# Criss-cross attention on one core: three products instead of four between value and probability pairs

## The chip, the cores and the metric

The kernel runs on one core of a Trainium2 chip. The metric is device microseconds (us) of one execution, the median of several runs. The engines are PE (TensorE matmul; PEld is its weight load), DVE (VectorE), ACT (ScalarE), POOL (GpSimd) and SP (SyncE, which here only issues DMAs).

## The reference

The input x has 8 images of 512 channels and 96 x 96 pixels. q and k are 64-channel projections of x, v is a 512-channel projection. Each pixel attends to the 96 pixels of its column and the 96 of its row:

```python
eH = einsum('bchw,bcpw->bhwp', q, k)      # own column; the pixel itself is masked
eW = einsum('bchw,bchp->bhwp', q, k)      # own row
att = softmax(concatenate([eH, eW], axis=3), axis=3)
outH = einsum('bcpw,bhwp->bchw', v, att[..., :H])
outW = einsum('bchp,bhwp->bchw', v, att[..., H:])
return gamma * (outH + outW) + x
```

All tensors are f32. The kernel gets more precision out of narrower matmuls by splitting a number into a high and a low part (a "pair") and adding products of the parts in PSUM.

## The kernel before, in words

The work is one loop over the 8 images (called image 0 to 7 here). Within an image the stages follow one another, with little overlap between one image and the next:

- **Projections.** 36 blocks of 256 pixels. ACT and DVE split x into fp32r pairs (L467, L664), PE multiplies with three products for each pair of pairs (`three_products`, L861 to L868: high by high, high by low, low by high). v is written to DRAM as f16 pairs, pixel by pixel (L475, L672, the stores of L324). The low part of q and k goes through POOL (L422, L423). Row scores and their exponentials run between the blocks.
- **Column scores** (L939 to L943), with DVE for the maxima and ACT for the exponentials, and then a short joint softmax step (L776 to L801).
- **Attention of channel tile 0, "normalise"** (`attend(0, o, normalise=True)`, L960 to L990, called from L996). It runs over the 24 groups of 4 columns, then over the 24 groups of 4 rows. For each group POOL multiplies the exponentials by their factor (L449), PE transposes the result, four transposes of 96 x 96 f32 (L957), ACT writes the high f16 part (L549) and DVE the low one (L806), and PE multiplies 4 strips of v pairs with 4 strips of probability pairs (L986). DVE adds the PSUM bank to the accumulator of the tile (L841). The transposes run two groups ahead (`AHEAD`), through four PSUM banks; the products use four other banks. In the row half ACT also adds the bias to finished strips (L559) and issues their stores (L563).
- **Attention of channel tiles 1 to 3** (`attend(t, o)`, called from L999), with the probability pairs kept on chip: for each of 3 tiles x 2 directions x 24 groups only the products (L986) and the add (L827). For these and for tile 0, v comes back from DRAM.

In the attention of one image SP issues 96 loads of v pairs (L384), 384 KB each, which is two groups of 4 strips with 96 x 8 pieces of 512 bytes. There are six buffers `v_in`; a load into one of them waits until PE has done the second group that used it before (`o_mm`, L383), and nothing else on SP comes between, so the loads are in order. ACT issues the accumulator loads of the next tile (L589) and the output stores (L563) on its own queue. PE takes a group when its v is there (`v_loaded`, L978), when the add that used its PSUM bank four groups ago is done (`acc_added`, L980), and for tile 0 when DVE has written its low part (`p_ready`, L976). The next image starts on PE when ACT has finished the last strip of tile 3 (L559), issued its store and converted the first block of x (L467).

The lines that matter most, the four products of one strip:

```python
for a in range(2):
    v = v_in[u][:, half * G + g, a, :]
    for c in range(2):
        last = nc.tensor.matmul(
            dst[:, g, :], v, parts[o][:, h * G + g, c, :],
            start=(a == 0 and c == 0), stop=(a == 1 and c == 1),
        )
```

Of the kernel before, what the change touches and what calls it, by code (L numbers as in the profile page):

```python
# [24 lines left out]
def criss_cross_attention(nc, x, wqkT, wvT, bqk, bv, gamma, out):  # L25
# [29 lines left out]
    G = 4  # L55
# [32 lines left out]
    def place(name, shape, dt, at=None):  # L88

        size = 1  # L90
        for n in shape[1:]:
            size *= n
        size *= 2 if dt in (BF16, F16) else 4
        where = base[0] if at is None else at
        t = nc.alloc_sbuf_tensor_at(name, shape, dt, offset=where)
        if at is None:
            step = 64 if size >= 64 else 32
            base[0] += (size + step - 1) // step * step
        return t, where
# [14 lines left out]
    parts = {  # L114
        o: prob[o][:, :, :].bitcast(F16).rearrange("p s (a q) -> p s a q", a=2) for o in (ROW, COL)
    }
# [38 lines left out]
    v_in = [place(f"v_in{u}", [L, VS, 2, P], F16)[0] for u in range(2)]  # L155
# [40 lines left out]
    with ExitStack() as ctx:  # L196
# [657 lines left out]
        def _(pe):  # L854
# [15 lines left out]
            with pe.Fori(0, B) as b:  # L870
# [80 lines left out]
                def transpose_group(n, u):  # L951

                    pe.wait_ge(e_grp_ready, n + 1)

                    pe.wait_ge(p_ready, n + 1)
                    for g in range(G):
                        last = nc.tensor.transpose(strip_bank[4 + u][:, g, :], e_grp[u][:, g, :], ident[:, :])  # L957
                    last.then_inc(pT_ready, 1)

                def attend(t, o, normalise=False):  # L960


                    n3 = ((b * CT + t) * 2 + (1 - o)) * NV
                    grp = (b * 2 + 1 - o) * NG
                    if normalise:
                        for h in range(AHEAD):
                            transpose_group(grp + h, h % U)
                    for load in range(NV * VU):
                        i, u = divmod(load, VU)
                        for half in range(2):  # L970
                            h = load * 2 + half
                            if normalise:
                                if h + AHEAD < NG:
                                    transpose_group(grp + h + AHEAD, (h + AHEAD) % U)

                                pe.wait_ge(p_ready, grp + h + 1 + U)  # L976
                            if half == 0:
                                pe.wait_ge(v_loaded[u], (n3 + i) * 16 + 16)  # L978

                            pe.wait_ge(acc_added, n3 * (2 * VU) + h + 1)  # L980
                            dst = out_bank[h % 4]
                            for g in range(G):
                                for a in range(2):
                                    v = v_in[u][:, half * G + g, a, :]
                                    for c in range(2):
                                        last = nc.tensor.matmul(  # L986
                                            dst[:, g, :], v, parts[o][:, h * G + g, c, :],
                                            start=(a == 0 and c == 0), stop=(a == 1 and c == 1),
                                        )
                            last.then_inc(o_mm, 1)  # L990


# [2 lines left out]
                for o in (COL, ROW):  # L995
                    attend(0, o, normalise=True)  # L996
                with pe.Fori(1, CT) as t:
                    for o in (COL, ROW):
                        attend(t, o)  # L999
# [23 lines left out]
```

## Time and profile before

| | |
|---|---|
| time, median of 3 runs | 4702.74 us (4691.79 to 4703.69) |
| span of the profiled execution | 4713.9 us |
| PE, PEld, DVE, ACT, POOL busy | 84%, 75%, 66%, 39%, 15% of the span |
| L986, the products of the attention | 24576 of the 39768 matmuls |
| mean granted TensorE clock | 0.86 of 2.4 GHz |
| DMA | 1109.71 MB, mean 235 GB/s |

The span runs from the first to the last instruction of one execution under the profiler. It is the only time that is known of that execution, and it is 11 us above the median of the runs. Times of the trace are counted from the start of the span. "Releaser" is what ended an engine's idle time. The DMA share of a stretch is the busy time of packets over 16 DMA engines, and can come out above 1 where packets overlap. PE is given as busy while a matmul is in flight, so for the pace of matmuls the starts of successive ones are compared.

### The profile page before, as it was taken

The numbers are of one execution on the slowest core, as the hardware profiler recorded it, in microseconds if no ns is written. First come the engines' busy times: TensorE is split into PE (matmuls) and PEld (weight loads), VectorE is DVE, ScalarE is ACT, GpSimd is POOL, SyncE is SP. The second block draws the span as 40 slices with busy tenths as digits, with TensorE's granted clock in tenths as the row PEclk, the third lists the DMA queues.
The fourth block names the chain that finished last, engine by engine and source line by source line (L and its number), as shares of the span: only waits on it lengthen the run. The fifth ranks groups of instructions, "written<-read, shape, count | busy, mean of one in ns | idle before, by whom it ended". The sixth has DMA issues, their size and how long they took to land.

```text
span 4713.9 us, 122493 instructions
## 1 busy us (share of the span) xinstructions
PE 3955.7 (84%) x39768; PEld 3541.7 (75%) x39768; DVE 3102.6 (66%) x4349; ACT 1839.5 (39%) x3947; POOL 706.6 (15%) x979
## 2 busy tenths in 40 slices
PE   3997689976899778997789977898778987799777
PEld 3887678866788667886778867787677877778777
DVE  6667566675676755767557676576765667667676
ACT  1554135541355313553145521455314543245432
POOL 0113001130011301113011130111301103011120
PEclk9997789977898878988799777897878978799687
DMA  8765987669875797757977489775897758977599
GB/s 265 231 207 197 290 244 229 196 212 297 244 227 176 237 299 235 229 156 256 290 240 230 146 265 290 234 230 157 264 289 230 230 166 256 294 232 228 179 256 284
DMA packets 1130201, 1109.71 MB, mean 235 GB/s; under 512 B 48528, under 2 KB 979856, under 8 KB 1127824
## 3 DMA queue, kind: packets, MB, share of 16 engines
q1 hardware_dynamic: 1044624, 803.63, 60.7%
q10 hardware_dynamic: 85248, 302.03, 17.7%
q8 instruction: 166, 2.72, 0.2%
q14 instruction: 163, 1.34, 0.1%
HBM read 775.16 MB, written 301.99 MB: 229 GB/s over the span
## 4 chain that ended last, share of the span: by engine, by line
PE 53%; DMA 16%; DVE 9%; issue 8%; ACT 5%; SPq 5%; ACTq 1%; DVEq 0%; POOL 0%; POOLq 0%
DMA v_in<-v_pixel_major 15%; PE banks L865 11%; PE banks L986 11%; PE banks L867 11%; PE banks L866 11%; SPq L384 5%; PE banks L886 3%; PE banks L883 3%; DVE x_lo L664 2%; DVE acc L841 2%; PE banks L957 2%; ACT x_hi L467 1%; PE banks L891 1%; DVE nmax L721 1%; ACT prob_row L501 1%
## 5 line engine op out<-in xcount | busy, mean ns | idle before, releaser
L827 DVE SCALAR_TENSOR_TENSOR acc<-banks,scales,acc 128x384 f32 x1152 | 863.0, 782 | 546.9 <-PE banks L986 527.6
L865 PE MATMUL banks<-wv_hi,x_hi 128*128 128x512 f32 x2304 | 923.4, 401 | 150.7 <-DVE x_lo L664 150.4
L866 PE MATMUL banks<-wv_lo,x_hi 128*128 128x512 f32 x2304 | 906.0, 393 | 0.0
L867 PE MATMUL banks<-wv_hi,x_lo 128*128 128x512 f32 x2304 | 904.4, 393 | 0.0
L986 PE MATMUL banks<-prob_col,v_in 96*128 96x96 f16 x12288 | 701.1, 225 | 226.8 <-DMA v_in<-v_pixel_major 164.0
L986 PEld LDWEIGHTS banks<-prob_col,v_in 96*128 96x128 f16 x12288 | 650.5, 109 | 277.4 <-issue 204.8
L986 PE MATMUL banks<-prob_row,v_in 96*128 96x96 f16 x12288 | 713.7, 227 | 169.6 <-DMA v_in<-v_pixel_major 127.5
L986 PEld LDWEIGHTS banks<-prob_row,v_in 96*128 96x128 f16 x12288 | 663.6, 110 | 212.8 <-issue 110.3
L559 ACT ACTIVATE acc<-acc,gbv_col (+1 forms) x384 | 358.6, 934 | 1150.4 <-DVE acc L827 1112.9
L664 DVE TENSOR_TENSOR x_lo<-x_raw,x_hi 128x1024 fp32r<-128x1024 f32 x288 | 396.5, 1379 | 480.1 <-ACT x_hi L467 479.9
L422 POOL TENSOR_TENSOR q_low<-qk_f,q_both 64x256 f32 x288 | 193.6, 672 | 3069.6 <-ACT k_hi L484 3047.9
L865 PEld LDWEIGHTS banks<-wv_hi,x_hi 128*128 128x128 f32 x2304 | 437.8, 190 | 249.5 <-issue 166.4
L672 DVE SCALAR_TENSOR_TENSOR v_out<-banks,scales,v_out 128x512 f16<-128x512 f32 x576 | 422.8, 746 | 215.4 <-ACT v_out L475 215.1
L475 ACT ACTIVATE v_out<-banks,scales 128x512 f16<-128x512 f32 x576 | 385.6, 685 | 375.5 <-PE banks L867 374.7
L867 PEld LDWEIGHTS banks<-wv_hi,x_lo 128*128 128x128 f32 x2304 | 436.7, 190 | 93.3
L866 PEld LDWEIGHTS banks<-wv_lo,x_hi 128*128 128x128 f32 x2304 | 438.1, 190 | 81.3
L883 PE MATMUL banks<-k_hi,q_both 128*96 (+1 forms) x1536 | 340.3, 279 | 42.9 <-POOL k_lo L423 24.5
L467 ACT CAST x_hi<-x_raw 128x1024 fp32r<-128x1024 f32 x288 | 301.5, 1049 | 186.8 <-DMA x_raw<-x 150.3
L624 DVE TENSOR_REDUCE xmax_blk<-x_next 128x1024 f32 (+1 forms) x288 | 348.4, 1210 | 0.0
L886 PE MATMUL banks<-k_lo,q_both 128*96 (+1 forms) x1536 | 339.3, 278 | 0.0
L866 PE MATMUL banks<-x_lo,wqk_hi 128*128 128x256 f32 x1152 | 326.5, 283 | 0.0
L867 PE MATMUL banks<-x_hi,wqk_lo 128*128 128x256 f32 x1152 | 326.3, 283 | 0.0
(84 smaller groups left out, 4766.3 us busy)
## 6 DMA issues: line engine op xcount, KB each, us to landing
v_in<-v_pixel_major SPq DMA_DIRECT2D x768, 384.0 KB, 8.6
x_raw<-x SPq DMA_DIRECT2D x288, 512.0 KB, 4.3
x_next<-x SPq DMA_DIRECT2D x288, 512.0 KB, 3.8
v_pixel_major<-v_out SPq DMA_DIRECT2D x576, 256.0 KB, 2.6
out<-acc ACTq DMA_DIRECT2D x384, 384.0 KB, 5.9
acc<-x ACTq DMA_DIRECT2D x16, 4608.0 KB, 19.3
acc<-x ACTq DMA_DIRECT2D x192, 384.0 KB, 8.9
x_first<-x SPq DMA_DIRECT2D x36, 512.0 KB, 7.5
```

The costliest lines, as they stand in the source:

```text
L467: nc.scalar.copy(x_hi[s][:, :, :], x_raw[s][:, :, :]).then_inc(x_hi_ready, 1)
L475: nc.scalar.activation(v_out[k][:, :, 0, :], bank[k][:, :].rearrange("p (t c) -> p t c", t=CT), ACT.Copy, scale=scales[:, SCALE_V:SCALE_V ...
L559: nc.scalar.activation(acc[k][:, px], acc[k][:, px], ACT.Identity, bias=gbv_col[:, t:t + 1]).then_inc(bias_added, 1)
L664: nc.vector.tensor_tensor(x_lo[s][:, :, :], x_raw[s][:, :, :], x_hi[s][:, :, :].bitcast(F32), ALU.subtract).then_inc(x_split, 1)
L672: nc.vector.scalar_tensor_tensor(out=v_out[k][:, :, 1, :], in0=bank[k][:, :].rearrange("p (t c) -> p t c", t=CT), scalar=scales[:, SCALE_V ...
L827: nc.vector.scalar_tensor_tensor(out=a, in0=out_bank[m % 4], scalar=scales[:, O_FACTOR:O_FACTOR + 1], in1=a, op0=ALU.mult, op1=ALU.add,).t ...
L865: nc.tensor.matmul(dst, s_hi, m_hi, start=(t == 0), stop=False)
L866: nc.tensor.matmul(dst, s_hi, m_lo, start=False, stop=False)
L867: last = nc.tensor.matmul(dst, s_lo, m_hi, start=False, stop=(t == CT - 1))
L883: nc.tensor.matmul(dst[:, g, :], q[:, strip, :], k_h[:, strip, :], start=(o == ROW or g == 0), stop=False)
L886: last = nc.tensor.matmul(dst[:, g, :], q[:, strip, :], k_l[:, strip, :], start=False, stop=(o == ROW))
L986: last = nc.tensor.matmul(dst[:, g, :], v, parts[o][:, h * G + g, c, :], start=(a == 0 and c == 0), stop=(a == 1 and c == 1),)
```

## The change

Of the four products for each strip, low v by low probability is left out. The three that stay are high v by high probability, high v by low probability, and low v by high probability, in this order; the last carries the semaphore update. Nothing else is touched: loads, splits, transposes, adds and stores are as before. The result thus lacks the product of the two low parts.

```diff
                             dst = out_bank[h % 4]
                             for g in range(G):
-                                for a in range(2):
-                                    v = v_in[u][:, half * G + g, a, :]
-                                    for c in range(2):
-                                        last = nc.tensor.matmul(
-                                            dst[:, g, :], v, parts[o][:, h * G + g, c, :],
-                                            start=(a == 0 and c == 0), stop=(a == 1 and c == 1),
-                                        )
+                                v_hi, v_lo = v_in[u][:, half * G + g, 0, :], v_in[u][:, half * G + g, 1, :]
+                                p_hi, p_lo = parts[o][:, h * G + g, 0, :], parts[o][:, h * G + g, 1, :]
+                                nc.tensor.matmul(dst[:, g, :], v_hi, p_hi, start=True, stop=False)
+                                nc.tensor.matmul(dst[:, g, :], v_hi, p_lo, start=False, stop=False)
+                                last = nc.tensor.matmul(dst[:, g, :], v_lo, p_hi, start=False, stop=True)
                             last.then_inc(o_mm, 1)
```

## Rows read from the trace of the kernel before

**Rows 1.** The page, costliest groups (line engine op, xcount | busy, mean ns | idle, releaser).
```profile
L986 PE MATMUL banks<-prob_col,v_in 96*128 96x96 f16 x12288 | 701.1, 225 | 226.8 <-DMA v_in<-v_pixel_major 164.0
L986 PE MATMUL banks<-prob_row,v_in 96*128 96x96 f16 x12288 | 713.7, 227 | 169.6 <-DMA v_in<-v_pixel_major 127.5
```

**Rows 2.** Busy time by stretch, image 1 (us; then clock, DMA share, GB/s).
```profile
652.90:970.20 317.30, 302.09 (x1706) 263.10 (x1706) 212.68 (x280) 163.28 (x396) 48.71 (x73) 0.91 0.62 196
985.00:1021.90 36.90, 33.69 (x492) 29.97 (x492) 33.04 (x49) 12.89 (x27) 22.97 (x29) 0.85 0.58 184
1021.90:1050.20 28.30, 25.85 (x489) 24.11 (x490) 24.85 (x49) 18.52 (x33) 15.34 (x19) 1.00 0.90 281
1050.20:1226.10 175.90, 130.97 (x2288) 124.39 (x2285) 107.58 (x144) 33.67 (x36) 0.00 (x0) 0.77 1.11 297
```

**Rows 3.** Who waited for whom, the same stretch of tiles 1 to 3 (us, times, longest).
```profile
SPq L384 <- PE banks L986: 13.1, 18, 1.5
...
PE banks L986 <- DMA v_in<-v_pixel_major: 33.7, 17, 7.2
```

**Rows 4.** Timeline of PE, image 1, first column groups (start us, us, instruction).
```profile
988.61 0.84 PE L957 MATMUL banks<-ident,e_grp 96*96 96x96 f32 x4
989.25 1.49 PE L986 MATMUL banks<-prob_col,v_in 96*128 96x96 f16 x16
990.53 0.84 PE L957 MATMUL banks<-ident,e_grp 96*96 96x96 f32 x4
991.16 1.49 PE L986 MATMUL banks<-prob_col,v_in 96*128 96x96 f16 x16
```

**Rows 5.** Timeline of DVE, image 1, middle of the column groups.
```profile
1008.05 0.73 DVE L806 SCALAR_TENSOR_TENSOR prob_col<-banks,prob_col 96x384 f16<-96x384 f32 x1
1008.52 1.12 DVE L841 SCALAR_TENSOR_TENSOR acc<-banks,scales,acc 128x384 f32<-128x384 f32 x1
1009.34 0.74 DVE L806 SCALAR_TENSOR_TENSOR prob_col<-banks,prob_col 96x384 f16<-96x384 f32 x1
1009.80 1.15 DVE L841 SCALAR_TENSOR_TENSOR acc<-banks,scales,acc 128x384 f32<-128x384 f32 x1
```

**Rows 6.** Stretch of the column groups, images 0 and 4 (columns as in rows 2).
```profile
403.20:438.40 35.20, 31.71 (x492) 27.43 (x492) 32.36 (x49) 12.88 (x27) 22.98 (x29) 0.91 0.61 194
2726.10:2763.80 37.70, 34.83 (x492) 31.46 (x492) 33.10 (x49) 12.91 (x27) 22.99 (x29) 0.81 0.54 170
```

**Rows 7.** Timeline of PE, image 1, from the columns to the rows.
```profile
1019.46 0.85 PE L986 MATMUL banks<-prob_col,v_in 96*128 96x96 f16 x16 [0.48 <-DVE prob_col L806]
1020.14 1.16 PE L957 MATMUL banks<-ident,e_grp 96*96 96x96 f32 x12
1022.63 0.85 PE L986 MATMUL banks<-prob_row,v_in 96*128 96x96 f16 x16 [1.32 <-DVE prob_row L806]
...
1023.65 0.84 PE L986 MATMUL banks<-prob_row,v_in 96*128 96x96 f16 x16
```

**Rows 8.** Timeline of ACT, image 1, row groups: two successive bias additions.
```profile
1033.41 0.93 ACT L559 ACTIVATE acc<-acc,gbv_col 128x768 f32<-128x768 f32 x1
...
1035.71 0.93 ACT L559 ACTIVATE acc<-acc,gbv_col 128x768 f32<-128x768 f32 x1
```

**Rows 9.** Stretch of the row groups, images 2, 3 and 4 (columns as in rows 2).
```profile
1601.20:1629.40 28.20, 25.97 (x487) 24.09 (x488) 24.77 (x48) 18.49 (x32) 15.26 (x19) 1.00 0.87 279
2180.40:2211.50 31.10, 28.87 (x487) 27.15 (x488) 25.15 (x48) 18.50 (x32) 15.28 (x19) 0.89 0.81 250
2763.80:2793.60 29.80, 27.57 (x487) 25.68 (x488) 24.92 (x48) 18.38 (x32) 15.31 (x19) 0.94 0.83 264
```

**Rows 10.** Chain of waits, last loads of image 0, then of image 6.
```profile
641.27 2.74 PE banks L986 x32
644.08 2.75 PE banks L986 x32
...
4127.93 1.55 PE banks L986 x32
```

## The prediction

> **What bounds the kernel now.** I read the page first. It makes the products of the attention look like the place to save: L986 is 24576 matmuls with over 1400 us of busy time, a quarter of which would go. The same rows show some 400 us of idle time ahead of them, mostly ended by the landing of v [rows 1], so I cut an image into its stages (the view of busy time by stretch) and asked of each which wait ends last.
>
> Image 1 has four stretches that count [rows 2]. Projections and scores, 317.3 us, hold none of the matmuls concerned. Tile 0 takes 36.9 us for its 24 column groups and 28.3 us for its 24 row groups. Tiles 1 to 3 take 175.9 us, with a DMA share of 1.11 at 297 GB/s, while PE is busy 131.0 and DVE 107.6 of those 175.9 us. So three quarters of the removed matmuls (4608 of 6144) stand in a stretch that the DMA engines fill. The list of waits says the same: there PE waited 33.7 us for v, and SP waited for PE to free a buffer only 13.1 us in 18 waits [rows 3].
>
> **Tiles 1 to 3.** A load brings two groups, 32 matmuls, of which 8 go. At full clock (2.4 GHz) 16 matmuls start and end in 0.68 us, from 1019.46 to 1020.14 [rows 7], 43 ns each; at the lower level (1.2 GHz) 16 take 1.28 us, from 989.25 to 990.53 [rows 4], 80 ns each. PE then needs 1.03 to 1.92 us for a load in place of 1.37 to 2.56 us, and the stretch brings 72 loads in 175.9 us, one in 2.44 us. What is late next is the same as now, the next load. I take nothing for these matmuls, because DMA work covers them. If that cover were gone, the most that earlier buffers could bring is by SP's waits: 18 waits x 8 matmuls x 43 ns = 6.2 us an image, 50 us in all; at 80 ns 11.5 and 92 us. At the other end it is nothing, and I stay there, since the share of 1.11 leaves the DMA engines no room; a loss could only come through the clock, and at the lower level 72 x 1.92 = 138 us still fit into 175.9.
>
> **The end of an image.** Behind the last load lie its 32 matmuls, one add, one bias addition and the turn to the next image, all in series. In image 0 the last two loads' matmuls ran at the lower clock, 2.74 us each; in image 6 the last took 1.55 us, at full clock [rows 10]. Five of the eight images look like image 0 and three like image 6. With 24 matmuls, 2.74 becomes 2.06 us: 5 x 0.69 = 3.4 us gained. The three others save 0.39 us if the clock stays up and lose 0.5 if it falls, since PE has less to do while it waits for loads; I take nothing for them.
>
> **Tile 0, columns.** The first groups start at the lower clock. From 989.25 to 991.16 a group takes 1.91 us [rows 4]: 0.64 for four transposes, 1.28 for 16 matmuls. Here PE is never idle and sets the pace. Later, at full clock, DVE sets it: successive adds start 1.28 us apart, from 1008.52 to 1009.80, with the low part between them and no gap [rows 5], while PE's own work is 0.34 + 0.68 = 1.02 us. A matmul removed at full clock is therefore worth nothing in the columns. One removed at the lower clock brings a group from 1.91 to 0.64 + 12 x 0.08 = 1.60 us, still more than DVE's 1.28, so PE still sets the pace. How long the clock is low: image 0 has a granted clock of 0.91 over 35.2 us, image 4 one of 0.81 over 37.7 us [rows 6], that is 2 x 0.09 x 35.2 = 6.3 us and 14.3 us at half rate. The eight images average about 10.4 us. The two rows check the mechanism: 8.0 us more at the low clock cost 2.5 us, 0.31 us each, and 1 - 1.28/1.91 is 0.33. Of the 10.4 us some 2.4 hold only the first transposes. In 8.0 us PE does 5.0 groups instead of 4.2, and each of the 0.8 is one that DVE's pace of 1.28 us need not serve later: 1.0 us an image, 8.2 us in all.
>
> **From columns to rows.** The last column group's 16 matmuls, the first 12 transposes of the rows, ACT and DVE stand in series: PE idles 1.32 us for the low part at 1022.63 [rows 7]. Four matmuls less, at 43 ns, bring 0.17 us, 1.4 us over eight images.
>
> **Tile 0, rows.** At full clock PE's groups are 1.02 us apart, from 1022.63 to 1023.65 [rows 7]; later ACT sets the pace, with 2.30 us from one bias addition to the next, two groups [rows 8], 1.15 us for a group. Here the quarter brings nothing at full clock: DVE's pair of instructions takes about 1.0 us too. But the clock matters. In image 2 it is 1.00 throughout and the stretch takes 28.2 us. In images 3 and 4 it is 0.89 and 0.94, and the stretch takes 31.1 and 29.8 us [rows 9]: 6.8 and 3.6 us at half rate, for 2.9 and 1.6 us, 0.43 us each. In both the clock fell where PE passes from columns to rows and waits. In the other six the same wait stands, and the clock held. With a quarter of the matmuls gone around it, PE has less to do just there, so I expect the clock to fall in nearly all images, for 5 us as in the mean of the two. A group then takes 1.60 instead of 1.15 us: 0.28 us for each us, 1.4 an image, 11.2 us, against the 4.5 us that images 3 and 4 pay today. That is 6.7 us lost.
>
> The rule that speaks most against the change is in the Trainium skill, "TensorE: Matmul & The Clock Gate", section "Part 1: The HAM clock gate": the lower clock is the default state, and activity of PE releases it. The trace agrees, with 0.85 in the column stretch against 1.00 in the row stretch behind it [rows 2]. By that rule alone, matmuls taken from a stretch in which PE waits give back less than their time, or nothing.
>
> **The sum.** -3.4 (end of images) - 8.2 (columns) - 1.4 (passage) + 6.7 (rows) = -6.3 us. The span of the profiled execution is 4713.9 us, 11 above the median of the runs, and nothing in its trace says where the 11 went; I take the difference from the median: 4702.7 - 6.3, or **4696 us**. About 0.3%, 14 us, is what a measurement of this kernel can tell from no change.
>
> **The rivals.**
> - *The clock holds in the passage* (17%). Then the 6.7 us are not lost: 13 us gained, 4689 us; 4686 if images 3 and 4 recover too. For it: six of eight images hold it today. Against it: less work for PE in just that place.
> - *The DMA work sets the end from tile 0 on* (15%). What tile 0 gains is then lost again to a later wait for v, and only the ends of images count: 4699 us. For it: a DMA share of 0.90 in the row stretch. Against it: 0.58 in the column stretch [rows 2], so transfers can move up.
> - *Buffers matter* (8%). The DMA engines have room after all, and SP's 18 waits shorten by 8 matmuls each: 50 us more, 4646 us. For it: the waits exist [rows 3]. Against it: the DMA share of 1.11 [rows 2].
> - *The clock stays down in tile 0, slower* (10%). PE, with less work in each group, keeps the lower clock once it has it, through the row groups: 24 x 1.60 + 2.5 for the passage = 40.9 us in place of 28.3, 12.6 us an image, 101 in all, 4790 us. Against it: at the lower clock PE is the slowest engine and never waits, and in images 3 and 4 the clock that fell was up again within the same stretch [rows 9]. This decides from 8 us at the lower clock in the row groups of each image (8 x 8 x 0.28 = 18 us, which eats the 13 gained and the 4.5 that are paid today), and comes out over 0.3% slower from about 14 us.
>
> **How the numbers follow.** My forecast has 50%. Its range comes from the unknowns: 0 to 10 us of low clock in the rows (14 us either way) and some 5 us from the spread of the DMA stretch. The range of 4670 to 4714 takes in the first two rivals, half the way to the third, and leaves out the rest of the third and the fourth, 18%. Faster by over 0.3% (below 4688.6): the third rival, about half of the first, and the low tail of the forecast, 0.28. Slower (above 4716.8): the fourth, 0.10. The same: 0.62.
>
> **What would show it.** L986 with 18432 matmuls. The stretch of tiles 1 to 3 unchanged at 174 to 180 us, with a DMA share near 1.1 and more idle time of PE, and a lower mean clock there, near 0.65. Column groups 1.60 us apart at the lower clock and 1.28 at full clock; the column stretch about 1 us shorter. Row stretches of 29 to 30 us with a clock near 0.9 in most images. The last load's matmuls at 2.06 us. The prediction is wrong if the stretch of tiles 1 to 3 becomes shorter by more than 3 us an image, if the row stretch grows past 33 us, or if the projections move at all.

## The result, and the profile after

The changed kernel takes 4695.7 us (median of 20 runs, 4681.57 to 4712.02) against 4706.32 us (20 runs, 4691.79 to 4720.07) for the kernel before: a ratio of 0.9975, with a 95% interval of 0.9964 to 0.9986, or 7 to 17 us gained. The span of its profiled execution is 4690.1 us. L986 has become three lines, 985 to 987, of 6144 matmuls each.

The page, costliest groups; the products of the columns, which answer to the first of [rows 1]:

```profile
L985 PE MATMUL banks<-prob_col,v_in 96*128 96x96 f16 x3072 | 577.0, 240 | 271.2 <-DMA v_in<-v_pixel_major 206.0
L986 PE MATMUL banks<-prob_col,v_in 96*128 96x96 f16 x3072 | 576.3, 240 | 0.0
L987 PE MATMUL banks<-prob_col,v_in 96*128 96x96 f16 x3072 | 575.8, 240 | 0.0
```

Three times 3072 matmuls stand where 12288 stood. The mean of one went up, from 225 to 240 ns, because more of them ran at the lower clock, and PE's wait for v grew. The busy sums of these lines say little: matmuls in flight overlap. The stages of image 1, by busy time (us, then PE, PEld, DVE, ACT, POOL, clock, DMA share, GB/s), answer to [rows 2]:

```profile
649.30:966.70 317.40, 302.19 (x1706) 263.10 (x1706) 212.28 (x280) 163.27 (x397) 48.80 (x73) 0.91 0.62 196
...
981.10:1016.10 35.00, 28.43 (x396) 24.27 (x396) 32.40 (x49) 12.94 (x27) 23.06 (x29) 0.88 0.62 195
1016.10:1047.20 31.10, 27.45 (x393) 24.58 (x394) 25.13 (x50) 18.51 (x32) 15.25 (x19) 0.84 0.82 250
1047.20:1223.60 176.40, 119.50 (x1712) 110.85 (x1708) 107.48 (x144) 33.66 (x36) 0.00 (x0) 0.65 1.11 297
```

The columns are 1.9 us shorter, the rows 2.8 us longer at a clock of 0.84 instead of 1.00, and tiles 1 to 3 look as before in this image, at a clock of 0.65 instead of 0.77. The first column groups on PE, still at the lower clock, and two adds on DVE later on answer to [rows 4] and [rows 5]:

```profile
984.39 0.84 PE L957 MATMUL banks<-ident,e_grp 96*96 96x96 f32 x4
...
985.99 0.84 PE L957 MATMUL banks<-ident,e_grp 96*96 96x96 f32 x4
```

```profile
1008.15 1.04 DVE L841 SCALAR_TENSOR_TENSOR acc<-banks,scales,acc 128x384 f32<-128x384 f32 x1
...
1009.48 1.05 DVE L841 SCALAR_TENSOR_TENSOR acc<-banks,scales,acc 128x384 f32<-128x384 f32 x1
```

Groups are 1.60 us apart where they were 1.91, and adds at full clock 1.33 us apart, no faster than before (1.28).

As to tiles 1 to 3, one image is not enough: over the eight images they sum to 1391.6 us instead of 1410.0. These are single executions: the six profiled ones with three products and full loads there, whatever else they change, range from 1388.2 to 1405.9 us with a mean of 1395.0, and a kernel with four there, the first of the experiments below, has 1411.1. What changed in that stretch can be seen in the list of waits, which answers to [rows 3]:

```profile
SPq L384 <- PE banks L987: 5.4, 12, 1.2
...
PE banks L985 <- DMA v_in<-v_pixel_major: 52.5, 34, 7.3
```

PE waits longer for v, 52.5 us instead of 33.7, and SP waits less for PE, 5.4 us instead of 13.1. That PE's matmuls lay on the path can be seen in the chain of waits of the kernel before (the chain of work that ended last). In tiles 1 to 3 of image 1 it runs from a landing of v through PE's matmuls, which free buffers, to SP's next loads and their landing:

```profile
1161.45 9.48 DMA v_in<-v_pixel_major
1171.05 5.30 PE banks L986 x64
1176.47 6.26 PE banks L986 x96
1182.99 1.45 SPq L384
...
1191.31 7.88 DMA v_in<-v_pixel_major
```

PE's matmuls are 29.2% of the chain over this stretch; in the changed kernel they are 18.3%. The passage from columns to rows on PE, image 1, answers to [rows 7]:

```profile
1014.23 1.16 PE L957 MATMUL banks<-ident,e_grp 96*96 96x96 f32 x12
1016.84 0.26 PE L985 MATMUL banks<-prob_row,v_in 96*128 96x96 f16 x1 [1.45 <-DVE prob_row L806]
```

PE idles 1.45 us here, and the clock then fell. In the row stretch it is below 0.93 in seven of the eight images, of which these are images 2 and 3, to be read beside [rows 9]:

```profile
1597.80:1627.30 29.50, 25.35 (x393) 23.18 (x394) 24.93 (x49) 18.73 (x32) 15.13 (x19) 0.88 0.86 268
2174.20:2201.90 27.70, 23.01 (x395) 19.90 (x396) 24.74 (x49) 18.41 (x32) 15.13 (x19) 1.00 0.92 288
```

Only image 3 kept the full clock, and it is the quickest. Last, the end of image 0 in the chain of waits, which answers to [rows 10]:

```profile
640.54 0.26 PE banks L985
...
642.80 0.63 DVE acc L827
```

From the last load's first matmul to the start of the last add it is 2.26 us, where it was 646.98 - 644.08 = 2.90. All eight images now look like this one.

### The profile page after: what moved, and what is told of

Same layout as the page of the kernel before. It is cut to its first block, busy times and chain, and to the rows that moved or that the text cites. A ratio compares the mean times of both kernels' runs of the same rounds, so it can differ in the third digit from the quotient of the medians.

```text
span 4690.1 us, 110205 instructions
## 1 busy us (share of the span) xinstructions
PE 3825.1 (82%) x33624; PEld 3377.8 (72%) x33624; DVE 3100.2 (66%) x4349; ACT 1842.6 (39%) x3947; POOL 707.3 (15%) x979
## 4 chain that ended last, share of the span: by engine, by line
PE 48%; DMA 17%; issue 9%; SPq 9%; DVE 9%; ACT 6%; ACTq 2%; POOL 0%; DVEq 0%; POOLq 0%
DMA v_in<-v_pixel_major 15%; PE banks L865 12%; PE banks L866 11%; PE banks L867 11%; SPq L384 8%; PE banks L886 3%; PE banks L883 3%; PE banks L985 2%; DVE acc L841 2%; DVE x_lo L664 2%; PE banks L987 2%; PE banks L986 2%; ACT x_hi L467 1%; PE banks L957 1%; ACT acc L559 1%
## 5 line engine op out<-in xcount | busy, mean ns | idle before, releaser
L985 PE MATMUL banks<-prob_col,v_in 96*128 96x96 f16 x3072 | 577.0, 240 | 271.2 <-DMA v_in<-v_pixel_major 206.0
L985 PE MATMUL banks<-prob_row,v_in 96*128 96x96 f16 x3072 | 596.9, 245 | 235.7 <-DMA v_in<-v_pixel_major 187.9
L985 PEld LDWEIGHTS banks<-prob_col,v_in 96*128 96x128 f16 x3072 | 360.7, 117 | 334.0 <-issue 175.7
L986 PE MATMUL banks<-prob_row,v_in 96*128 96x96 f16 x3072 | 597.4, 245 | 0.0
L987 PE MATMUL banks<-prob_row,v_in 96*128 96x96 f16 x3072 | 597.1, 245 | 0.0
L985 PEld LDWEIGHTS banks<-prob_row,v_in 96*128 96x128 f16 x3072 | 368.9, 120 | 297.2 <-issue 151.3
L986 PE MATMUL banks<-prob_col,v_in 96*128 96x96 f16 x3072 | 576.3, 240 | 0.0
L987 PE MATMUL banks<-prob_col,v_in 96*128 96x96 f16 x3072 | 575.8, 240 | 0.0
L987 PEld LDWEIGHTS banks<-prob_row,v_in 96*128 96x128 f16 x3072 | 374.6, 122 | 0.0
```

The lines of the kernel that those rows point to most:

```text
L985: nc.tensor.matmul(dst[:, g, :], v_hi, p_hi, start=True, stop=False)
L986: nc.tensor.matmul(dst[:, g, :], v_hi, p_lo, start=False, stop=False)
L987: last = nc.tensor.matmul(dst[:, g, :], v_lo, p_hi, start=False, stop=True)
```

## The experiments

The ratios below are to the kernel before, run on the same chip. "Sum" is over the eight images of one profiled execution, from the first transpose of tile 0 to the last add of the columns, then of the rows, then of tile 3.

**Tile 0 alone, and tiles 1 to 3 alone.** The three products stand behind a condition and the four in the other case; the second kernel has `if not normalise`:

```diff
+                            if normalise:
...
+                                    last = nc.tensor.matmul(dst[:, g, :], v_lo, p_hi, start=False, stop=True)
+                            else:
...
```

> Three products in channel tile 0 alone, four in tiles 1 to 3, so the product of the low parts is left out in tile 0 only. Theory A (the DMA work covers tiles 1 to 3; only tile 0 and the end of an image answer): the columns gain some 10 us and the rows lose some 7 us over the eight images, in all -3 us against the kernel before, ratio 0.9993, and the stretch of tiles 1 to 3 stays at 1410 us in sum. Rival B (buffers that come free sooner shorten tiles 1 to 3): the same here, since tiles 1 to 3 are untouched; A and B part in the next run.

> Three products in tiles 1 to 3 alone, four in tile 0, so the product of the low parts is left out in three of four tiles. Theory A: only the last load's matmuls gain, -1.5 to -3.4 us in all, ratio 0.9993 to 0.9997. Rival B: the whole gain of the change and a little more comes from here, -10 to -18 us, ratio 0.996 to 0.998, and the stretch of tiles 1 to 3 sums to about 1390 us instead of 1410.

Tile 0 alone measured 0.9995 (0.9986 to 1.0004), -2 us, no change that can be told. Tiles 1 to 3 alone measured 0.9967 (0.9954 to 0.9980), -15.5 us, with an interval of -9 to -22. Its one profiled execution does not show this in the stretch itself: 1405.9 us in sum where rival B expected about 1390. That execution, at 4706.0 us, was the longest of the six, so the gain rests on the times and on the mean of the six sums above. The ends of images account for 1.5 of it: five last loads at 2.74 us and three at 1.53 became eight at 2.10. So about 14 us come from the stretch that theory A, the one of the prediction, had called covered. Rival B was right as to the place.

**One product instead of four**, a larger dose, in all tiles and then in tiles 1 to 3 alone:

```diff
-                                nc.tensor.matmul(dst[:, g, :], v_hi, p_hi, start=True, stop=False)
-                                nc.tensor.matmul(dst[:, g, :], v_hi, p_lo, start=False, stop=False)
-                                last = nc.tensor.matmul(dst[:, g, :], v_lo, p_hi, start=False, stop=True)
+                                last = nc.tensor.matmul(dst[:, g, :], v_hi, p_hi, start=True, stop=True)
```

> High v by high probability alone, one product of four, everywhere; the three products with a low part are left out. Theory A: in tile 0 PE needs 0.64 + 4 x 0.08 = 0.96 us a group even at the lower clock, less than DVE's 1.28 and ACT's 1.15, so the columns go to about 33 us and the rows to about 28 us an image whatever the clock does; the last load's matmuls go to 0.7 us; tiles 1 to 3 keep 174 to 176 us less that. In all about -28 (columns) -4 (rows) -12 (ends), -44 us, ratio 0.991. Rival B: tiles 1 to 3 shorten by three times what a quarter brought, -30 to -50 us more, ratio 0.981 to 0.985.

> One product (high by high) in tiles 1 to 3, four in tile 0; the three products with a low part are left out of three of four tiles. After the first runs theory A (tiles 1 to 3 do not answer) is in doubt: three products in these tiles alone measured a ratio of 0.9967. If PE's work there counts, this gives about -44 us (the stretch of tiles 1 to 3 with one product was 1365 us in sum against 1410), ratio 0.990 to 0.992, all of it in that stretch. If theory A holds and the first runs were scatter, only the ends of images gain, -12 us, ratio 0.9975.

In all tiles: 0.9865 (0.9844 to 0.9886), -64 us, between the two expectations. In tiles 1 to 3 alone: 0.9929 (0.9910 to 0.9948), -33 us, less than the -44 expected. Image 1 of the kernel with one product in all tiles, by stage:

```profile
975.70:1009.60 33.90, 29.10 (x204) 22.00 (x204) 31.89 (x49) 12.64 (x26) 22.84 (x29) 0.50 0.62 190
1009.60:1037.70 28.10, 23.10 (x193) 18.50 (x192) 24.70 (x50) 18.88 (x33) 15.30 (x19) 0.56 0.93 286
1037.70:1205.90 168.20, 58.90 (x565) 42.79 (x564) 101.63 (x144) 33.66 (x36) 0.00 (x0) 0.50 1.10 305
```

Columns and rows take 33.9 and 28.1 us with the clock near 0.5 throughout: with so little work PE is not the slowest engine even at 1.2 GHz, and the clock costs little. (The row stretch of three products took 27.7 us at full clock in image 3 above.) Tiles 1 to 3 need 168 us, at an unchanged DMA share of 1.10. In the kernel with one product in tiles 1 to 3 alone, some 10 of the 33 us are the ends of images: from the last load's first matmul to the start of the last add it is 1.19 us in all eight, where it was 2.45 on average. The other 23 are not.

**The moment at which a buffer comes free.** Three kernels. In the first, PE does one product, frees the buffer, and then does 24 matmuls for each load on probabilities alone into a bank nobody reads, so that its work is as before. The other two keep all four products and only let SP wait longer, in all tiles, before it loads into a buffer: two more groups (+ 4 for + 2, a whole load) or one (+ 3).

```diff
...
+                            last.then_inc(o_mm, 1)
+                            if not normalise and half == 1:
+                                for g in range(2 * G):
+                                    for _ in range(3):
+                                        nc.tensor.matmul(
+                                            bank[6][:, 0:L], prob16[o][:, h // 2 * 2 * G + g, 0:P],
+                                            parts[o][:, h // 2 * 2 * G + g, 1, :], start=True, stop=True,
                                         )
...
```

```diff
-                                    sp.wait_ge(o_mm, (n3 * VU + u) * 2 + 2)
+                                    sp.wait_ge(o_mm, (n3 * VU + u) * 2 + 4)
```

> As the run above, but behind the update that frees a buffer PE does 24 more matmuls for each load, of the same size, on probabilities alone, into a PSUM bank that nobody reads: as many matmuls as before the change, while each buffer comes free after 8 of them instead of 32. Theory B1 (a buffer that comes free sooner lets SP keep more loads in flight, and the DMA engines move more): most of the gain of the run above stays, ratio 0.991 to 0.994. Theory B2 (PE's reads of SBUF, or its work as such, slow the DMA): the gain goes, but for at most 12 us at the ends of images, ratio 0.9975 to 1.

> The kernel before with all four products, but a load into a buffer waits for one more load's two groups: five buffers are in use at a time instead of six. All work is the same. Theory B1: with one load less in flight of some five, tiles 1 to 3 get longer by 3 to 10%, +40 to +140 us, ratio 1.01 to 1.03. Theory B2, and theory A: nothing that can be told from no change, ratio 0.998 to 1.003.

> The kernel before with all four products, but a load into a buffer waits for one more group instead of one more load (two groups), which cost 29 us. All work is the same. Theory B1 (the moment at which buffers come free sets part of the time of tiles 1 to 3): a dose of one half, +10 to +20 us, ratio 1.002 to 1.004. Rival (a step: only the loss of a whole buffer counts): 0.999 to 1.001.

A load later measured 1.0061 (1.0048 to 1.0075), +29 us; a group later 1.0038 (1.0022 to 1.0054), +18 us. Both are clear of no change with all work the same, and tiles 1 to 3 sum to 1436.5 and 1422.7 us, so when a buffer comes free does set part of the time; the full dose cost less than expected, the half dose what was expected. The list of SP's waits for PE in tiles 1 to 3 of image 1, first a load later, then a group later:

```profile
SPq L384 <- PE banks L986: 58.5, 53, 2.9
```

```profile
SPq L384 <- PE banks L986: 43.4, 51, 1.9
```

and in tiles 1 to 3 of image 1 with one product, without and then with the spare matmuls:

```profile
SPq L384 <- PE banks L985: 0.4, 2, 0.2
```

```profile
SPq L386 <- PE banks L987: 1.2, 5, 0.4
```

Summed over eight images these waits were 101 us before, 30 after the change, 37 with three products in tiles 1 to 3 alone, 5 with one; 338 us with loads a group later and 504 with loads a load later. The times without the ends of images (and for the change without tile 0) go the same way within their scatter, in the same order: 0, -12, -14, -23, +18, +29 us. The price of a microsecond of wait is not the same both ways: about 0.2 us where waits were taken away by the change, 0.08 and 0.07 where they were added. The spare matmuls are less clear. That kernel measured 0.9955 (0.9942 to 0.9969), -21 us, of which 11 are the ends: 10 us remain of 23, between what B1 and B2 expected. SP's waits stay low (15 us in sum), but PE is late for the next load: in image 1 it waited for v 23 times, where it waited 58 times without the spare matmuls. Whether the lost 13 us are this lateness, PE's reads of SBUF, or in part scatter stays open.

**Half of v's bytes**, to see what does set the pace (`strips` is 8 in tile 0 and 4 in the others):

```diff
...
-                                        vT_load[o][b, tp * 2 + par, :, bass.ds((i * VU + u) * VS, VS), :],
...
+                                v_in[u][:, 0:strips, :, :].rearrange("p s a c -> p s (a c)"),
+                                vT_load[o][b, t, :, bass.ds((i * VU + u) * VS, strips), :],
...
```

> The changed kernel, but in tiles 1 to 3 each load brings only the first 4 of its 8 strips, so half of v's bytes are not read there and the products take stale strips from the buffer. If the DMA sets the pace of tiles 1 to 3, they go from 174 to about 120 us an image, where DVE's 48 x 3 adds of 0.78 us (112 us) become the bound: about 4260 us in all. If PE or DVE set it already, the time stays within 2% of 4696 us.

One run, 4327.4 us. Tiles 1 to 3 of image 1:

```profile
1008.70:1128.50 119.80, 95.60 (x1710) 84.06 (x1706) 101.60 (x144) 29.44 (x32) 0.00 (x0) 0.89 0.92 294
```

119.8 us, as expected, with DVE busy for 101.6 of them. So the loads do set most of the pace of that stretch when they are full. The total is 67 us above the expected 4260, most of it where one image turns to the next (93 us in sum instead of 39). In the chain of waits at the end of image 1, six bias additions of ACT (L562) and the issues of their stores stand there one behind the other, about 1.75 us each, where the kernel before and the changed kernel have one.

**The clock in the passage.** The changed kernel, with extra matmuls where PE waits:

```diff
...
+                                if o == COL and h >= NG - AHEAD:
+                                    fill(8)
+                                if o == ROW and h == 0:
+                                    fill(24)
                                 pe.wait_ge(p_ready, grp + h + 1 + U)
```

> The changed kernel with 40 small extra matmuls (96 x 32 by 96 x 96, bf16, into PSUM partitions that nobody uses): 8 before each of the last two column groups and 24 before the first row group, where PE waits. Theory C (the row stretch lost 7 us because PE had too little to do in the passage and the clock fell): the clock stays at 1.00 in the row stretch of most images, which goes back to about 28.3 us; -12 us against the changed kernel, ratio to the kernel before 0.995. Rival D (the rows became slower for another reason, the clock being a bystander): the row stretch stays at 29.8 us on average or grows by the extra matmuls, ratio 0.9975 or above.

0.9938 (0.9925 to 0.9950), a little better than the expected 0.995: quicker with more work. Row stretches of images 1 to 3:

```profile
1017.00:1044.60 27.60, 23.16 (x400) 19.97 (x397) 24.63 (x49) 18.40 (x32) 15.01 (x19) 1.00 0.91 285
1592.90:1620.60 27.70, 23.46 (x402) 20.08 (x400) 24.72 (x50) 18.41 (x32) 15.12 (x19) 1.00 0.92 285
2172.90:2200.60 27.70, 23.50 (x403) 20.12 (x401) 24.74 (x50) 18.40 (x32) 15.12 (x19) 1.00 0.92 286
```

The clock holds, and all eight are at 27.7 us, a sum of 221.5 instead of 238.6. Theory C stands; D falls.

**Without the passage, and with a warm start.** The first row groups' transposes and low parts move among the last column groups; then extra matmuls also fill PE's wait ahead of tile 0, 150 in one kernel and 230 in the last.

```diff
-                                if h + AHEAD < NG:
+                                if o == COL or h + AHEAD < NG:
                                     transpose_group(grp + h + AHEAD, (h + AHEAD) % U)
...
+                        elif o == COL:
+                            low_parts(ROW, h + AHEAD - NG, (h + AHEAD) % U)
...
+                for _ in range(150):
+                    nc.tensor.matmul(bank[7][L:P, 0:L], ident_bf[:, 0:P - L], diag_bf[:, 0, :], start=True, stop=True)
                 pe.wait_ge(factor_row_ready, b + 1)
```

> The changed kernel, with the first two row groups' transposes and low parts put among the last two column groups, as for all other groups, so that PE does not wait in the passage from columns to rows. Theory C (the clock falls where PE has too little to do): PE's waits of some 1.4 us and the 12 transposes in series go, and the clock stays at 1.00: about -2.5 us in the columns and rows and -1.4 us of low clock an image, -30 us against the changed kernel, ratio to the kernel before 0.991. Rival: DVE and ACT set the pace there anyway and the passage only moves; 0.9938 as with the extra matmuls, or worse.

> As the run above, and 150 small extra matmuls while PE waits for the softmax factors ahead of tile 0, so that the first column groups start at full clock. Theory C: the column stretch loses its part at the lower clock, 10 us an image at 0.19 us each, -13 to -15 us beyond the run above, ratio 0.988, with a clock near 1.00 in the columns and groups 1.30 us apart from the first. Rival: the clock falls again before the first group, because POOL's first product is late, and nothing comes of it; 0.991.

> As the run with 150 extra matmuls ahead of tile 0, with 230: those 150 ended 3.74 us before the first transposes, and the clock fell again in that gap. Theory C: with the gap filled the first column groups run at full clock, about 1.30 us apart; the column stretch sums to about 276 us instead of 289 and the ratio is 0.988 to 0.990. Rival (the column stretch is bound by DVE from the first add on, and the low clock there costs nothing once the rows run ahead): the column stretch stays at 287 to 290 us, ratio 0.992 to 0.994.

Without the passage: 0.9924 (0.9906 to 0.9942), near the expected 0.991, with row stretches of 25.9 us at full clock; the first row groups' transposes now stand in the column stretch, which is longer for it. With 150 extra matmuls: 0.9940 (0.9923 to 0.9957), nothing gained; the timeline of PE shows why, 3.74 us without work between them and the first transposes:

```profile
968.03 8.49 PE L996 MATMUL banks<-diag_bf,ident_bf 96*32 96x96 bf16 x150
980.26 2.45 PE L960 MATMUL banks<-ident,e_grp 96*96 96x96 f32 x12 [3.74 <-POOL e_grp L449]
```

and the clock, 1.00 from 973 to 979 us, was 0.50 from 979 to 989. With 230: 0.9894 (0.9877 to 0.9910), 4665.5 us, the quickest of all that compute the three products. Image 1, columns and rows:

```profile
980.70:1015.40 34.70, 27.41 (x430) 22.40 (x428) 33.17 (x51) 13.64 (x28) 24.91 (x31) 1.00 0.68 205
1015.40:1041.20 25.80, 21.89 (x359) 17.98 (x358) 23.53 (x47) 17.92 (x31) 13.31 (x17) 1.00 0.94 296
```

Five of the eight column stretches look like this one, three stayed at 36 us; in sum 281.5 us instead of 288.9, half of what was expected. DVE is busy for 33.2 of the 34.7 us, so PE's clock has little left to give here.

The versions with the three products beside one another (the sums are of one execution each):

| kernel | ratio (95%) | columns, rows, tiles 1 to 3 (sums, us) |
|---|---|---|
| before | 1 | 292.4, 231.5, 1410.0 |
| the change | 0.9975 (0.9964 to 0.9986) | 281.8, 238.6, 1391.6 |
| spare matmuls in the passage | 0.9938 (0.9925 to 0.9950) | 282.4, 221.5, 1393.6 |
| no passage | 0.9924 (0.9906 to 0.9942) | 288.9, 207.0, 1399.8 |
| no passage, 230 spare matmuls | 0.9894 (0.9877 to 0.9910) | 281.5, 207.1, 1390.8 |

## Why the prediction came out as it did

The time was forecast at 4696 us and the direction was right, but one step of the sum failed, and other errors made up for part of it. That the measured 4695.7 us lies so near is luck: the forecast started from 4702.7 us, 3.6 below the median of the 20 runs, and forecast 6.3 us of gain, where the medians differ by 10.6.

- **Tiles 1 to 3** ("I take nothing for these matmuls, because DMA work covers them"). This step failed. Three products there gain about 14 us without the ends of images, 1.8 us an image, which stays under the 3 us that the prediction had set as the sign of being wrong. Most of the pace is the loads', as half the loads showed, but a share of 1.11 did not mean that there was no room: the chain of waits ran through PE's matmuls, 101 us in sum of SP's waits for PE stood in that stretch, and the change took 70 of them. The working had a sign of it: at the lower clock four products need 2.56 us a load, a load came every 2.44 us, and the clock averaged 0.77 there [rows 2]. The later loads show that the moment of release counts; that it accounts for all of the 14 us is not shown, as the spare matmuls lost 13 of 23 us with SP's waits still low. The rival "buffers matter" had the place right with 8% and priced it at 50 us, 3 to 4 times too much: it counted every removed matmul behind a wait as time.
- **The columns and the passage**, forecast at -9.6 us. In the six profiled executions with four products in tile 0 the columns sum to 288.3 us on average (285.2 to 292.4), in the two with three products there (the change, and tile 0 alone) to 282.6: -5.7 us. The mechanism was right: groups at the lower clock are 1.60 us apart as forecast, and at full clock DVE's adds still set the pace. The size was too large, in part because the low-clock time of 10.4 us was read from one execution that had more of it than the other five (7.6 to 9.4 us).
- **The rows**, forecast at +6.7 us. 231.2 us on average in those six, 238.6 in each of the two: +7.4. The clock fell in seven of eight images, and the extra matmuls showed that the clock is the cause. The Trainium skill, "TensorE: Matmul & The Clock Gate", "Part 1: The HAM clock gate", has the lower clock as the default, which PE's activity releases; the row stretch of image 1 agrees, 0.84 with PE waiting in the passage and 1.00 with the wait filled. Tile 0 as a whole thus gave nothing, as its own run says.
- **The ends of images**, forecast at -3.4 us, came to -1.5: the three images that had ended at full clock now end at the lower one.
- Tile 0 (+1.7 by the means, -2.9 forecast) and the ends came out 6.5 us worse than forecast, tiles 1 to 3 14 us better: 7.5 us better in all, where the measured ratio is 5.5 us better than the forecast -6.3.

## What to carry to other kernels

Work taken from an engine that is not the slowest is not free of effect: it frees buffers sooner for the queue that feeds it (look at that queue's own list of waits, not at the DMA share), and it can cost TensorE its clock in a place where it then becomes the slowest engine. A stretch in which PE waits briefly between two dense phases is the place to look; closing the gap and filling the wait ahead of tile 0 with spare matmuls, on top of the change, brought the ratio from 0.9975 to 0.9894, more than the quarter of the products did by itself. Neither was tried on the kernel before.

## What was not expected of the hardware

A DMA share above 1 goes with very different rates. In the kernel before, image 1, with loads of v alone and then with stores beside them:

```profile
1192.00:1202.00 10.00, 9.00 (x192) 8.14 (x190) 9.66 (x13) 0.93 (x1) 0.00 (x0) 1.00 1.19 227
1210.00:1218.00 8.00, 6.07 (x87) 5.87 (x88) 2.62 (x5) 3.48 (x4) 0.00 (x0) 0.59 1.09 366
```

The share is higher where the rate is lower, 1.19 at 227 GB/s against 1.09 at 366 GB/s. The packets differ too, 502 bytes on average in the first window and 1073 in the second. So a share above 1 does not tell how fast data moves, nor that no more could.
